# Second low-rank products of a token mix: eight of ten as one single-pass product over 96 stacked rows

## The edit

Two mixes (`WHOLE = 2`, the first two of the first half) stay as they were, with `mw2` cut to them. For the other eight, `lora` is split into a part rounded to fp32r (`lora_hi`, on ScalarE) and the remainder (`lora_lo`, on VectorE). Transfers copy the 32 rows of the mix three times into a tile of 96 rows (high, low, high), and the weight `mw2s` has rounded, rounded and remainder rows, so that one fp32r product gives the sum of three. The transfers stand on the SyncE queue ahead of `parts_store(b + 1, range(4))`.

```diff
+WHOLE = 2
-        mw2 = sb("mw2", [128, NMIX, D])
+        mw2 = sb("mw2", [128, WHOLE, D])
+        mw2s = sb("mw2s", [96, NMIX, D], f32r)
+        lora_hi = [rounded(f"lora_hi{l}", HIGH + 12288 + 512 * l, [128, 1, HALF]) for l in (0, 1)]
+        lora_lo = [rounded(f"lora_lo{l}", 9728 + 1024 * l, [128, 1, HALF]) for l in (0, 1)]
+        stack_at = {(0, 2): 13312, (0, 3): 13824, (0, 4): 14336, (1, 0): 14848,
+                    (1, 1): 11264, (1, 2): 11776, (1, 3): 12288, (1, 4): 12800}
+        mix_in = {(f, mi): rounded(f"mix_in{f}{mi}", at, [96, 1, HALF]) for (f, mi), at in stack_at.items()}
...
     setup, SyncE
-                for f in range(NMIX):
+                for mi in range(WHOLE):
+                    f = MIX_ORDER[mi]
                     r = 32 * f if f < 4 else 96
-                    load(mw2[r:r + 32, f, :], b_mat[5][f, :, :])
+                    load(mw2[r:r + 32, mi, :], b_mat[5][f, :, :])
+                for r in (0, 32, 64):
+                    load(w2[r:r + 32, :, :], b_mat[5].rearrange("f r n -> r f n"))
     setup, VectorE, after all loads and ahead of the feed-forward weights
+                dve.tensor_copy(mw2s[:, :, :], w2).then_inc(s_cast, 1)
+                dve.wait_ge(s_cast, 1)
+                dve.tensor_tensor(mw2s[64:96, :, :], w2[64:96, :, :], mw2s[64:96, :, :].bitcast(f32), ALU.subtract).then_inc(s_cast, 1)
     SyncE, behind x0_in(b + 1)
+                    for (f, mi), t_ in mix_in.items():
+                        fi = MIX_ORDER[mi]
+                        l, r = (0, 32 * fi) if fi < 4 else (1, 96)
+                        sp.wait_ge(lora_low, 3 * b + 1 + f + f * l)
+                        for k, part in enumerate((lora_hi, lora_lo, lora_hi)):
+                            sp.dma_start(t_[32 * k:32 * k + 32, 0, :].bitcast(f32),
+                                         part[l][r:r + 32, 0, :].bitcast(f32)).then_inc(mix_ready[f, mi], 16)
     ScalarE, in lora_out
+                            if n == 2:
+                                for mi in range(WHOLE, NMIX):
+                                    act.wait_ge(mix_ready[0, mi], 48 * (b + 1))
+                            if n != 1:
+                                p = slice(96 * l, 128)
+                                wait_emptied(act, b, "lora", n)
+                                act.activation(lora_hi[l][p, 0, :], lora[p, l, HALF * f:HALF * f + HALF],
+                                               ACT.Copy).then_inc(lora_high, 1)
     VectorE
+                    def lora_rest(n):
+                        l, f = n % 2, n // 2
+                        p, cols = slice(96 * l, 128), slice(HALF * f, HALF * f + HALF)
+                        dve.wait_ge(lora_high, 3 * b + 1 + (n - 1 if f else 0))
+                        if n == 2:
+                            for mi in range(WHOLE, NMIX):
+                                dve.wait_ge(mix_ready[0, mi], 48 * (b + 1))
+                        dve.tensor_tensor(lora_lo[l][p, 0, :], lora[p, l, cols], lora_hi[l][p, 0, :].bitcast(f32),
+                                          ALU.subtract).then_inc(lora_low, 1)
...
                     ln_means(2, b, 1, stats, mv)
+                    lora_rest(0)
                     ln_norm(2, b, 1, xres, xn, mv, rstd)
...
                     mixed(3)
+                    lora_rest(2)
+                    lora_rest(3)
                     mixed(4)
     TensorE, in mix_item
-                        mm(bank(b, "mix", n)[:, :], mw2[:, fi, 128 * co:128 * co + 128],
-                           lora[:, fi // 4, HALF * f:HALF * f + HALF], start=True, stop=True).then_inc(filled, 1)
+                        cols = slice(128 * co, 128 * co + 128)
+                        if f == 0 and mi < WHOLE:
+                            last = mm(bank(b, "mix", n)[:, :], mw2[:, mi, cols], lora[:, fi // 4, 0:HALF], start=True, stop=True)
+                        else:
+                            pe.wait_ge(mix_ready[f, mi], 48 * (b + 1))
+                            last = mm(bank(b, "mix", n)[:, :], mw2s[:, fi, cols], mix_in[f, mi][:, 0, :], start=True, stop=True)
+                        last.then_inc(filled, 1)
```

More of the change, by code:

```diff
@@ L393, in build @@
         xxx_done = sem("xxx_done")
+        lora_high = sem("lora_high")
+        lora_low = sem("lora_low")
+        mix_ready = {key: sem(f"mix_ready{key[0]}{key[1]}") for key in stack_at}
         mix_added = sem("mix_added")
@@ L443, in build @@
         wr = rounded("wr", WR_AT, [128, 1, NW])
+        w2 = arena[0:96, 5120:5120 + NMIX * D].rearrange("p (f n) -> p f n", f=NMIX)
         ones = arena[96:99, ONES_AT:ONES_AT + 512].bitcast(bf16).rearrange("p (a n) -> p a n", a=1).broadcast_to([3, NH, T])
@@ L488, in _ @@
                 sp.wait_ge(s_ones, 16)
-            NLOAD = 3 + NH + 2 + 4 + 1 + NMIX + 4 + 1 + 2 + 4 + 3
+            NLOAD = 3 + NH + 2 + 4 + 1 + WHOLE + 3 + 4 + 1 + 2 + 4 + 3
             @block.gpsimd
```

## What the kernel has to compute

```python
xx = jnp.concatenate([jnp.zeros_like(x[:, :1]), x[:, :-1]], axis=1) - x
xxx = x + xx * maa_x
lora = jnp.tanh(xxx @ maa_w1).reshape(B, T, 5, D_MIX)        # D_MIX = 32
m = jnp.einsum('btfd,fdc->fbtc', lora, maa_w2)               # maa_w2: 5 x 32 x 256
xw = x + xx * (maa_w + m[0])                                 # likewise xk, xv, xr, xg with m[1..4]
r, k, v = xr @ Wr, xk @ Wk, xv @ Wv
g = jnp.tanh(xg @ gate_w1) @ gate_w2
w = time_decay + jnp.tanh(xw @ decay_w1) @ decay_w2
```

## Where the time went without the edit

| what | us |
|---|---|
| kernel, median of three runs | 3330.21 |
| the profiled execution, its own time | 3334.78 |
| its span | 3333.0 |
| TensorE busy in the span | 2892.8 (87%) |
| VectorE busy | 2403.5 (72%) |
| GpSimd busy | 1454.7 (44%) |
| ScalarE busy | 1314.1 (39%) |
| TensorE busy from 1150 to 1208 us, the mix stage of one batch | 56.63 of 58 |
| VectorE busy in the same stretch | 37.37 |
| GpSimd busy in the same stretch | 28.77 |
| mean share of the DMA engines there | 0.06 |

### One profiled run, no edit

One profiled execution on the slowest core, in us unless ns is written; L12 is line 12 of the kernel. 1 busy time (PEld: TensorE's weight loads), 2 busy tenths in 40 slices (PEclk: granted clock), 3 DMA queues, 4 the chain that ended last, 5 costly groups with the idle time before them and its releaser, 6 DMA issues.

```text
span 3333.0 us, 46581 instructions
## 1 busy us (share of the span) xinstructions
PE 2892.8 (87%) x16832; PEld 1782.4 (53%) x16832; DVE 2403.5 (72%) x4593; ACT 1314.1 (39%) x2753; POOL 1454.7 (44%) x1644
## 2 busy tenths in 40 slices
PE   2398989989899898999889898898988989899898
PEld 1135565355653666445663457635566355653567
DVE  4485687767877678766778658786587866877666
ACT  0164314733247323463225532365313743247322
POOL 0134463345624456234552436434463344623454
PEclk9699999999999999999999999999999999999999
DMA  4700024000240003300051002400024000240000
GB/s 133 131 2 2 19 39 97 2 1 20 41 95 2 1 20 65 71 2 10 14 88 45 2 10 40 101 7 2 19 39 97 2 1 19 40 84 2 1 1 14
DMA packets 70611, 114.97 MB, mean 34 GB/s; under 512 B 9451, under 2 KB 62731, under 8 KB 64187
## 3 DMA queue, kind: packets, MB, share of 16 engines
q1 hardware_dynamic: 67091, 110.72, 16.8%
q10 hardware_dynamic: 3264, 0.79, 0.1%
HBM read 74.69 MB, written 33.65 MB: 33 GB/s over the span
## 4 chain that ended last, share of the span: by engine, by line
PE 50%; DVE 24%; POOL 13%; issue 5%; ACT 3%; DMA 3%; SPq 0%; DVEq 0%; POOLq 0%; ACTq 0%
PE PB L1396 6%; PE PB L1410 6%; PE PB L1483 6%; PE PB L1426 6%; PE PB L1498 5%; DVE mxp L1085 4%; DVE arena L1265 4%; PE PB L1540 3%; DVE arena L1274 2%; PE PB L1575 2%; DVE attn L1007 2%; POOL rstd L601 2%; PE PB L1565 2%; DMA arena<-augT 2%; PE PB L1370 2%
## 5 line engine op out<-in xcount | busy, mean ns | idle before, releaser
L1085 DVE TENSOR_REDUCE mxp<-PB 128x1 f32<-128x512 f32 (+3 forms) x1216 | 723.2, 651 | 150.8 <-PE PB L1399 96.3
L838 ACT ACTIVATE arena<-PB 128x512 f32<-128x512 f32 (+3 forms) x1536 | 658.2, 512 | 390.5 <-PE PB L1410 342.3
L1396 PE MATMUL PB<-arena 96*128 96x512 bf16 (+3 forms) x1536 | 463.0, 343 | 49.7 <-DMA arena<-parts 31.6
L1410 PE MATMUL PB<-arena 99*128 99x512 bf16 (+3 forms) x1536 | 444.9, 335 | 51.7 <-DMA arena<-augT 27.0
L694 POOL TENSOR_TENSOR hl<-arena,hh 128x512 fp32r<-128x512 f32 x192 | 251.6, 1311 | 316.9 <-ACT hh L865 313.9
L1483 PE MATMUL PB<-xh,wgu 128*128 128x512 f32 x768 | 318.9, 415 | 31.5 <-DVE xl L1141 18.8
L1426 PE MATMUL PB<-arena 128*32 128x512 f32 (+3 forms) x3072 | 326.5, 499 | 8.5 <-POOL arena L670 8.5
L1483 PE MATMUL PB<-xl,wgu 128*128 128x512 f32 x768 | 312.0, 406 | 0.0
L1396 PEld LDWEIGHTS PB<-arena 96*128 96x128 bf16 x1536 | 151.2, 100 | 282.8 <-DVE mxp L1085 95.7
L714 POOL TENSOR_TENSOR arena<-arena,xT 128x512 f32<-128x512 f32 x160 | 184.1, 1174 | 261.8 <-DVE arena L1207 261.8
L670 POOL TENSOR_SCALAR_AFFINE_SELECT arena<-arena 128x512 f32<-128x512 f32 x256 | 162.0, 635 | 295.3 <-ACT arena L838 267.7
(11 more groups left out here) (143 smaller groups left out, 5437.9 us busy)
## 6 DMA issues: line engine op xcount, KB each, us to landing
arena<-parts SPq DMA_DIRECT2D x112, 256.0 KB, 9.3
parts<-arena SPq DMA_DIRECT2D x192, 128.0 KB
arena<-parts SPq DMA_DIRECT2D x16, 768.0 KB, 17.3
arena<-in_x SPq DMA_DIRECT2D x16, 512.0 KB, 7.2
arena<-parts SPq DMA_DIRECT2D x16, 512.0 KB, 19.5
xres<-in_x SPq DMA_DIRECT2D x16, 512.0 KB, 4.5
out<-xres SPq DMA_DIRECT2D x16, 512.0 KB, 13.7
wgu<-arena SPq DMA_DIRECT2D x2, 768.0 KB, 4.5
```

What stands on the lines that cost most here:

```text
L838: act.activation(pt[:, U % 3, h, 0:n], bank(b, "score", t)[:, 0:n], ACT.Exp, scale=DH ** -0.5).then_inc(act_emptied, 1)
L1085: dve.reduce_max(mxp[:, k // 2 % 2, hs[0]:hs[-1] + 1, col:col + 1], bank(b, "max", t)[:, 0:n * len(hs)].rearrange("p (h n) -> p h n", n=n) ...
L1396: last = mm(ps, qst[0:AUG, i // 4, HG * (k // 2) + h, 128 * (i % 4):128 * (i % 4) + 128], kst[0:AUG, s0 // HALF, HG * (k // 2) + h, 0:n], ...
L1410: mm(ps[:, 0:n], kst[0:AUG + 3, j // 4, h, 128 * (j % 4):128 * (j % 4) + 128], qst[0:AUG + 3, f, h, HALF - n:HALF], start=True, stop=True) ...
```

## Measured

The kernel now needs 1.5% less time.

| | before | after |
|---|---|---|
| kernel, median (four runs each) | 3328.16 us | 3277.49 us |
| lowest and highest | 3325.54, 3333.70 us | 3274.59, 3279.69 us |
| ratio, 95% interval | | 0.9845 (0.9828 to 0.9862) |
| span of the profiled execution | 3333.0 us | 3277.1 us |
| TensorE busy | 2892.8 us | 2819.9 us |

The kernel is 50.7 us faster by the medians (forecast: 60.2 us against the 3328.16 us measured here), inside the stated range.

The account below looks back on a forecast made before the run. TensorE was taken to bound the low-rank mix stretch; 10.0 us a batch from shorter pairs, less give-backs, left 8.5, or 68 for eight. 3330 - 68 + 3 = 3265, stated as 3268 us, range 3250 to 3296.

Parts of the forecast that it names:

- The main cause: Low-rank mix stretch, TensorE waited for: eight product pairs fall from 1.72 to 0.47 us each, 10.0 us a batch.
- the gain is carried to the end of the stage: Work behind the low-rank mix stretch is chained to its last mix and moves up with it; 8.5 us a batch.
- what is given back: Losses at hand-overs in the mix stretch, taken off the 10.0 us a batch, leaving 8.5 us.
- the wait for VectorE's difference: Later half's first product needs the mixing input's difference from VectorE; TensorE would be there about 0.7 us earlier.
- the first stack of the later half: After VectorE's fourth mix, two remainders and a 2.5 us transfer bring it at 1166.7 us, TensorE about 1167; 0.5 us charged.
- the last mix: Behind the last pair come VectorE and GpSimd; VectorE's rotary work ahead hardly leaves room, 0.3 us.
- the first remainder: VectorE's first subtraction for the split falls into a gap where VectorE waits for GpSimd; nothing charged.
- The copies at the start: New copies at the kernel's start add about 3 us once.
- the last batch: It has less to overlap, so the forecast was set at 3268 us instead of the summed 3265.
- The rival: Stacking transfers land after 19.5 us: near 3395 us; at 9.3 us, a small gain. Slower by over 0.2%: 0.04.

## Review

### Why the prediction was right in its mechanism, and where its terms were off

**The main cause holds.** The prediction said that eight pairs of products a batch fall from 1.72 to 0.47 us each, 10.0 us a batch, in a stage where TensorE is what is waited for. With everything of the change in place but the eight products in fp32 again, the kernel took 3338.9 us against 3332.8 us before (ratio 1.0014), a pair took 1.72 us again, and the stage was 0.34 us longer than before: the shorter pairs are the whole gain. The Trainium skill, FP8 and Floating Point Precision, section "TensorE Precision Notes", counts four passes through the array for true fp32; the trace agrees in size, with products 0.86 us apart in fp32 and about 0.23 us apart in fp32r, a factor of 3.7.

**That the gain is carried to the end of the stage holds too.** 7.24 us are gained at VectorE's last mix, and 7.24 us still at the first level of the recurrence.

**The step that failed in size is what is given back.** I charged 1.5 us a batch (0.7 for the wait for VectorE's difference, 0.5 for the first stack of the later half, 0.3 for the last mix, nothing for the first remainder). Measured are 2.76 us:

- The first remainder was to cost nothing, as VectorE has a gap there. It runs in that gap, and still costs 0.32 us. VectorE's subtraction ran from 1527.04 us, and GpSimd's power of the norm, which releases VectorE's next work, took 1.32 us beside it instead of 1.01 us. With the remainders left out it took 1.01 us and the 0.32 us was back.
- The wait for VectorE's difference, ahead of the second half's `lora` product: the first two pairs brought 1.59 us, not 2.50, so 0.91 us instead of 0.7. TensorE stood 0.73 us. The rest is the end of the pair before the wait: a pair lasts 0.73 us from the start of its first record to the end of its last, but where TensorE need not wait the next product starts 0.56 us behind the pair's start.
- The stack for the first mix of the later half: 0.52 us instead of 0.5, with 0.29 us of waiting. That this came out is luck. My sum had VectorE's fourth mix, two remainders of 0.65 us and 2.5 us of transfer end at 1166.7 us, just ahead of TensorE at 1167; its own terms give 1167.2, behind TensorE. In the kernel only one remainder stands ahead of that stack and took 1.1 us, and the three transfers took 3.2 us from the first issue to the last landing. And without the split the same 0.52 us was lost a little later, behind VectorE's work for the next batch.
- The last mix: 0.62 us instead of 0.3, and not for the reason that I gave, that VectorE's rotary work ahead of it leaves hardly any room. That work ended at 1574.28 us and the mix began at 1574.32 us, 3.94 us behind the second r product; in the last batch of the kernel without the split, where there is no rotary work, it began 3.93 us behind it. The rotary work cost next to nothing. What is missing is half of the last pair: VectorE's last mix starts behind its first product, 0.87 us before and 0.24 us after, so that the shorter second product brings nothing. The prediction counted eight whole pairs where seven and a half are waited for.
- 0.4 us that I had no term for: 0.1 us ahead of each of the two r products and 0.2 us ahead of the second w product.

It was tempting to blame the split, since all its parts are new. Without the split (no remainders, copies or transfers) the stage gained 7.55 us, so the split costs 0.3 us of the missing 2.76. The totals do not resolve this (ratio 0.9828 and 0.9845, their intervals overlap). The other 2.45 us are missing with no part of the split in the kernel. The last batch, which has no work for a next batch, tells how they divide: there the kernel without the split gained 8.50 us. So about 0.95 us a batch goes with the work for the next batch, which VectorE and TensorE do in between, and 1.50 us is missing without that work too: 0.63 us of it is the half pair, and 0.48 us was lost in the first two pairs, where TensorE waited 0.40 us for GpSimd's addition to a mix. This compares different batches of one run; no run took the next batch's work out of the others. The one run that tried another order (VectorE's differences ahead of its rotary unit) held a PSUM bank some 4.6 us longer and took 3304.0 us.

**Two small terms had the wrong sign or size.** The copies at the start were to add 3 us. They put the first norm 1.4 us back (GpSimd's first power at 60.9 us instead of 59.5), and of that nothing is left at the first `lora` product, which came at 337.4 us instead of 338.8, and at 338.8 in the run that differs by the fp32 products alone. And the last batch was to gain less than the others, since it "has less to overlap": it gained 0.9 us more, as there is no next batch's work in it to wait behind.

**From the stage to the total, a part stays open.** Seven batches at 7.24 and one at 8.16 us make 58.8 us. With 1.4 us at the start this is 60.2 us; the profiled pair differs by 55.9 us, as the feed-forward stages, the attention of the next batch and the rest behind the stage came out 4.3 us longer in sum. The medians differ by 50.7 us. The other runs fall short in the same direction: without the split the stages gained 61.4 us and the medians 56.4 us, with the remainders alone left out 61.3 and 52.0 us, with the changed order 33.3 and 28.8 us, and with the products back in fp32 the stages lost 2.9 us and the median 6.1 us. Runs of one kernel lie up to 13 us apart (3332.9 to 3346.2 us), so a single difference of this size says little, but from the stages alone to the medians it is 3 to 9 us each time. No run isolates where it lies.

**The rival did not come.** Transfers that land after 9.3 or 19.5 us, as the loads of the attention's parts do, would have taken most of the gain or more. These of 64 KB landed after 2.0 us, and with the remainders left out and all 24 transfers kept, the stage was as short as without any transfer.

### What to carry to other kernels

Shortening products on the engine that is waited for pays in full only while the engines that turn their results round have room: compare their queues with the new pace of the products, place by place, and charge each place where the queue is unbroken. And count only the products that the next link waits for: of the last pair, one of two. Here 2.8 of the 10.0 us were missing: 0.6 for that uncounted half pair, 0.3 for the change's own extra work, and the rest at hand-overs between the engines and behind the work for the next batch. Before moving a unit in such a queue, look up whose PSUM bank it frees: in the run with VectorE's differences moved ahead of its rotary unit TensorE stood 3.04 us in each of seven batches, with a spell at half clock behind the one looked at.

### What the runs showed of the hardware that I had not expected

VectorE and GpSimd slow each other even in small operations. Beside VectorE's subtraction of two tiles in SBUF, GpSimd's power over 128x4 elements took 1.32 us against 1.01 us (timelines of VectorE and GpSimd, changed kernel):

```profile
1527.04 0.71 DVE L1251 TENSOR_TENSOR lora_lo<-arena,lora_hi 128x512 fp32r<-128x512 f32 x1 [0.18 <-ACT lora_hi L925]
```

```profile
1527.30 1.32 POOL L625 TENSOR_TENSOR rstd<-mv,half_neg 128x4 f32<-128x4 f32 x1
```

And beside GpSimd's additions (1546.10 to 1548.69 us) the same subtraction, which takes 0.69 us at its shortest, takes up to twice as long, also over 32 rows. These are two subtractions, the first of 1.14 us over 128 rows, the second of 1.47 us over 32 rows:

```profile
1546.60 2.64 DVE L1251 TENSOR_TENSOR lora_lo<-arena,lora_hi 128x512 fp32r<-128x512 f32 x2
```

The Trainium skill, SBUF — State Buffer, section "Who interferes with whom", says that a VectorE instruction with two SBUF inputs contends with a GpSimd instruction that reads SBUF. Both cases here are of that kind, and the trace agrees, with the durations above.

A small transfer holds the queue that issues it for some 0.6 us, so the 15 later transfers of a batch keep SyncE busy from 1547.8 to 1557.2 us, and the next batch's stores begin behind them (timeline of SyncE, changed kernel):

```profile
1556.57 0.59 SPq L602 DMA_DIRECT2D mix_in<-lora_hi  x1
1557.20 3.14 SPq L582 DMA_DIRECT2D parts<-arena  x5
```

Nothing was seen to wait longer for these stores: TensorE's only wait for the parts loaded back is the one at the first attention, 30.7 us against 31.6 us before. And after a stand of 3.04 us the granted clock of TensorE went from 1.00 (2.4 GHz) to 0.50 (1.2 GHz) in the stretch from 1552 to 1554 us and was back at 1.00 from 1556 us on, in the run with the changed order on VectorE; stands of 0.7 us in the changed kernel left it at 1.00.
